# Local attention on eight cores: GpSimd's long instructions in halves and another order of calls

## What was changed

Three of GpSimd's instructions of 1024 columns are each issued as two of 512: the additions for queries and keys, and the product of the probabilities, whose second half (pairs 4 to 7) goes first. Their semaphores now count two for each tile, and TensorE turns each half of the probabilities as soon as that half is there. TensorE turns one half between the two halves of the scores, and the other right behind them, with the first feed-forward product after both. On GpSimd the tokens go ahead of the table. On ScalarE the first copy of turned probabilities goes ahead of the first GELU, the copy of the values ahead of the third, and the first softmax half ahead of the norms; the table loads become calls of their own at the same places. On VectorE the centering goes ahead of the sums, and the addition of the output ahead of the queries' norm.

```diff
                 def add_q(j):
                     if ATTENDS[j]:
                         pool.wait_ge(q["q_parts"], before(j) + 1)
-                        pool.tensor_tensor(qr[:], qr[:], t2[:], ALU.add).then_inc(q["q_added"], 1)
+                        for half in HEAD_HALVES:
+                            pool.tensor_tensor(qr[:, half], qr[:, half], t2[:, half], ALU.add).then_inc(q["q_added"], 1)
 
                 def add_k(j):
                     pool.wait_ge(q["k_parts"], j + 1)
-                    pool.tensor_tensor(kr[:], kr[:], t3[:], ALU.add).then_inc(q["k_added"], 1)
+                    for half in HEAD_HALVES:
+                        pool.tensor_tensor(kr[:, half], kr[:, half], t3[:, half], ALU.add).then_inc(q["k_added"], 1)
...
                         prh = pr[:].rearrange("p m f j -> p (m f) j")
-                        pool.tensor_tensor(prh, prh, rs[:].unsqueeze(2).broadcast_to([P, 2 * PAIRS, 64]), ALU.mult)\
-                            .then_inc(q["p_ready"], 1)
+                        for m in (PAIRS, 0):
+                            pool.tensor_tensor(prh[:, m:m + PAIRS], prh[:, m:m + PAIRS],
+                                               rs[:, m:m + PAIRS].unsqueeze(2).broadcast_to([P, PAIRS, 64]), ALU.mult)\
+                                .then_inc(q["p_ready"], 1)
...
                     tile(probabilities, i - 2)
-                    tile(table, i + 1)
                     tile(add_q, i)
                     tile(tokens, i + 1)
+                    tile(table, i + 1)
                     tile(add_k, i)
...
-                    pe.wait_ge(q["p_ready"], before(j) + 1)
+                    pe.wait_ge(q["p_ready"], 2 * before(j) + 2 - h)
...
                     tile(similar, i + 1, 0)
+                    tile(turn_p, i, 1)
                     tile(similar, i + 1, 1)
-                    tile(turn_p, i, 1)
+                    tile(turn_p, i, 0)
                     ff(ff_in, i, 0)
-                    tile(turn_p, i, 0)
                     tile(keys, i + 2)
...
                     ff(ff_shift, i - 1)
+                    tile(turned_p, i - 1, 1)
                     ff(ff_gelu, i - 1, 0)
-                    tile(turned_p, i - 1, 1)
                     tile(turned_p, i - 1, 0)
                     tile(squares, i + 1, 1)
                     ff(ff_gelu, i - 1, 1)
                     tile(key_halo, i + 1)
+                    tile(values, i)
                     ff(ff_gelu, i - 1, 2)
+                    ff(exp_set, i - 1)
                     tile(outputs, i - 1, 0)
                     tile(outputs, i - 1, 1)
+                    tile(softmax, i, 0)
                     tile(norms, i + 1)
-                    tile(softmax, i, 0)
-                    tile(values, i)
                     tile(softmax, i, 1)
...
                     tile(key_norm, i)
+                    ff(ff_center, i - 1)
                     tile(sums, i - 1)
-                    ff(ff_center, i - 1)
                     tile(query_parts, i + 1)
...
                     ff(ff_residual, i - 1)
+                    tile(add_output, i - 1)
                     tile(query_norm, i + 1)
-                    tile(add_output, i - 1)
```

More of the change, by code:

```diff
@@ L2000, in windowed_layers @@
         HALF = [slice(64 * e, 64 * e + 64) for e in range(2)]
+        HEAD_HALVES = [slice(0, INNER // 2), slice(INNER // 2, INNER)]
         heads = lambda t: t.rearrange("p (h d) -> p h d", d=DH)
@@ L2333, in ff_rstd, with gelu_set, exp_set @@
                     act.activation(fq[:, 0:n], fq[:, 0:n], ACT.Exp, scale=-0.5).then_inc(q["rstd"], 1)
+                def gelu_set(p):
                     act.preload_act_table_set(GELU)
+                def exp_set(p):
+                    act.preload_act_table_set(LN_EXP)
                 def ff_gelu(p, j):
@@ L2343, in ff_gelu @@
                        .then_inc(q["gelu"], 1)
-                    if j == NCH - 1:
-                        act.preload_act_table_set(LN_EXP)
                 act.preload_act_table_set(LN_EXP)
@@ L2368, in _ @@
                     ff(ff_rstd, i)
+                    ff(gelu_set, i)
             @block.vector
@@ L2402, in query_norm @@
                         dve.wait_ge(q["rnorm"], j + 1)
-                        dve.wait_ge(q["q_added"], before(j) + 1)
+                        dve.wait_ge(q["q_added"], 2 * before(j) + 2)
                         normed(qr, 0).then_inc(q["rotq"], 1)
@@ L2407, in key_norm @@
                     dve.wait_ge(q["rnorm"], j + 1)
-                    dve.wait_ge(q["k_added"], j + 1)
+                    dve.wait_ge(q["k_added"], 2 * j + 2)
                     normed(kr, HEADS).then_inc(q["rotk"], 1)
@@ L2439, in sums @@
                         dve.wait_ge(q["exp"], 2 * before(j) + 2)
-                        past(dve, "p_ready", before(j))
+                        past(dve, "p_ready", 2 * before(j))
                         own(dve.tensor_reduce(rs[:], pr[:].rearrange("p m f j -> p (m f) j"), AX_X, ALU.add))
```

## The program it belongs to

```python
def attn_layer(x, Wqkv, qs, ksc, Wo):
    qkv = x @ Wqkv
    q, k, v = jnp.split(qkv, 3, -1)          # 16 heads of 64, then sh(...)
    q = l2norm(q) * qs
    k = l2norm(k) * ksc
    q = q * cos * scale + rotate_half(q) * sin * scale
    k = k * cos * inv + rotate_half(k) * sin * inv
    out = local_attention(q, k, v)           # windows of 32, each sees itself and the one before
    return out @ Wo

def ffn_layer(x, g, bln, W1, b1, W2, b2):
    mu = x.mean(-1, keepdims=True)
    var = ((x - mu) ** 2).mean(-1, keepdims=True)
    xn = (x - mu) / jnp.sqrt(var + 1e-05) * g + bln
    a, gate = jnp.split(xn @ W1 + b1, 2, -1)
    return a * jax.nn.gelu(gate, approximate=False) @ W2 + b2

for i in range(6):
    x = attn_layer(shift_tokens(x), Wqkv[i], q_scale[i], k_scale[i], Wo[i]) + x
    x = ffn_layer(shift_tokens(x), ln_g[i], ln_b[i], W1[i], b1[i], W2[i], b2[i]) + x
```

## Baseline

| | us |
|---|---|
| median of 3 runs | 1487.03 |
| lowest and highest run | 1472.59, 1488.58 |
| the profiled execution | 1474.43 |
| its span (slowest core) | 1472.6 |

### Profiler output for the unedited kernel

The page is one execution under the profiler, slowest core; times in us unless marked ns, Lnnn a source line. Parts: engine busy times, 40 slices in busy tenths (PEclk is TensorE's granted clock), DMA queues, the critical chain, the costliest instruction groups (busy, mean ns, idle before and its releaser), DMA issues. The chain is left out here.

```text
span 1472.6 us, 58309 instructions; the slowest of 8 cores (1457.8 to 1472.6 us)
## 1 busy us (share of the span) xinstructions
PE 1176.2 (80%) x24870; PEld 873.6 (59%) x24870; DVE 1142.7 (78%) x2979; ACT 867.5 (59%) x1817; POOL 712.4 (48%) x686
## 2 busy tenths in 40 slices
PE   4246888888888889987875798998778888898885
PEld 2135666666676677766642466666556666665663
DVE  5888988999899998854234888897878888898761
ACT  5345555555566666563233477777667776776662
POOL 1436666666667676765111444443434444453420
PEclk9566787777889888998757899999999999999995
DMA  4000000000000000000032011131131131121010
GB/s 120 1 1 3 3 4 4 4 3 4 4 4 4 4 4 5 4 4 4 3 104 81 12 31 30 31 106 30 29 106 30 31 106 31 58 79 30 16 43 9
DMA packets 23379, 43.43 MB, mean 29 GB/s; under 512 B 4849, under 2 KB 15537, under 8 KB 22354
## 3 DMA queue, kind: packets, MB, share of 16 engines
q1 hardware_dynamic: 23122, 39.71, 9.1%
HBM read 22.27 MB, written 0.26 MB: 15 GB/s over the span
## 5 line engine op out<-in xcount | busy, mean ns | idle before, releaser
L2095 PE MATMUL ps<-layer_wqkv,xs 128*128 128x512 f32 x392 | 189.9, 615 | 20.1 <-DVE k_parts L2380 5.9
L1494 DVE TENSOR_TENSOR_SCAN ps<-small_consts,ps 128x64 f32<-128x64 f32 x512 | 150.1, 293 | 22.8 <-DVE rc_resets L1448 0.9
L634 POOL TENSOR_TENSOR rc_state_decayed<-rc_state,rc_p 128x256 f32<-128x256 f32 x128 | 91.9, 718 | 94.1 <-DVE rc_state L1509 92.8
L2079 POOL TENSOR_TENSOR pr<-pr,rs 128x1024 f32<-128x1024 f32 x32 | 60.9, 1902 | 133.0 <-DVE rs L2442 133.0
L2095 PEld LDWEIGHTS ps<-layer_wqkv,xs 128*128 128x128 f32 x392 | 71.6, 197 | 84.7 <-issue 83.8
L1481 DVE TENSOR_TENSOR ps<-rc_thresholds,ps 128x60 f32<-128x60 f32 x512 | 113.1, 221 | 10.5
L2291 ACT ACTIVATE pt<-ps 64x512 f32<-64x512 f32 x128 | 75.5, 590 | 60.9 <-PE ps L2160 58.6
L2052 POOL COPY xs<-xa 64x160 f32<-64x160 f32 x33 | 15.8, 478 | 175.8 <-PE ps L2095 107.1
L2073 POOL TENSOR_TENSOR kr<-kr,k_parts 128x1024 f32<-128x1024 f32 x33 | 77.7, 2355 | 41.7 <-DVE k_parts L2380 41.2
L2147 PE MATMUL ps<-kt,qt 64*32 64x64 f32 x4096 | 67.2, 222 | 32.1 <-ACT kt L2269 27.0
L2244 ACT ACTIVATE squares<-ps 128x1024 f32<-128x1024 f32 x65 | 66.6, 1024 | 43.9 <-PE ps L2095 43.0
(11 more groups left out here) (319 smaller groups left out, 3455.9 us busy)
## 6 DMA issues: line engine op xcount, KB each, us to landing
vs<-vs SPq DMA_DIRECT2D x33, 384.0 KB, 3.5
layer_wqkv<-in_wqkv SPq DMA_DIRECT2D x6, 1536.0 KB, 8.7
vs<-vs SPq DMA_DIRECT2D x32, 128.0 KB, 3.4
layer_wo_pairs<-in_wo SPq DMA_DIRECT2D x6, 512.0 KB, 8.8
layer_w<-in_w SPq DMA_DIRECT2D x6, 341.0 KB, 7.0
layer_w<-in_w SPq DMA_DIRECT2D x6, 192.0 KB, 6.2
x_stream<-in_x SPq DMA_DIRECT2D x4, 256.0 KB, 8.0
gate_wff<-in_L_attn_Wff SPq DMA_DIRECT2D x3, 256.0 KB, 3.2
```

The source lines that it names most:

```text
L634: return pool.tensor_tensor(out, x, y, ALU.mult)
L1494: dve.tensor_tensor_scan(links[:, to:to + SCAN], s.ratios, links[:, link(k):link(k) + SCAN], 0.0, ALU.mult, ALU.add).then_inc(q["resets"], 1)
L2095: ins = pe.matmul(ps[:, bank0 + m, :], xs[:, j % 2, HALO:HALO + TILE], wqkv[:, l % 2, col + 512 * m:col + 512 * m + 512], start=True, stop ...
```

## On the chip

Change in run time: +0.96%.

The changed kernel took 1501.63 us (median of 22 runs, 1484.37 to 1562.76) against 1485.29 us for the kernel before (22 runs). The ratio is 1.0096, with a 95% interval of 1.007 to 1.0122: about 1% slower.

A forecast was written before the change was run, and what follows sets the result against it. The prediction took VectorE (84% busy) and TensorE (87%) to share the limit, with GpSimd at 44%. Its terms, 13 + 6 - 3 = 16 us, led from 1487 to 1471 us, range 1449 to 1494 us.

The forecast's parts named there:

- GpSimd has time to spare, so its halves cost nothing: GpSimd, busy 44%: its halves cost nothing by themselves and pay where another engine waits for a long GpSimd instruction.
- One half of the probabilities turned between the scores: 13 us: TensorE and ScalarE: copies could start about 1 us earlier; 0.4 us counted for each of 32 tiles, 13 us gained.
- The layer norm's product: 6 us: VectorE: twelve wide products average 1310 ns, 10 us too much in all; halves and sums behind the centering gain 6 us.
- free one: VectorE: a layer norm's product that nothing stretches, taken as 444 ns against 1310 ns for the twelve wide ones.
- The output's addition ahead of the norm: 3 us against, 22 us at the worst: VectorE: queries' norm could come 0.7 us later, mostly taken up by TensorE's projection; 0.1 us a tile, 3 us lost.
- The way to the slower side that was named: Each step waits in full for VectorE's mixed product: 0.7 us for 32 tiles, 22 us, 1509 us; over 1% slower: 0.19.

## Looking back

### Why the prediction was wrong

**The main cause.** The kernel became 1.0% slower (ratio 1.0096, 1.007 to 1.0122) because, at six places of the last three layers, TensorE now stands idle for 2.4 to 2.6 us in one piece ahead of turning the keys (before: 0.8 to 1.0 us there and 0.8 us a little earlier), and the clock that is granted to it behind that falls to 1.2 GHz for a while: in 36 of 36 cases, where it was 13 of 48. With the wait filled by superfluous transposes, which start nothing earlier, the kernel took 0.9987 of the time before; with only the table put back ahead of the tokens, 1.0011. The wait comes from the order on GpSimd: its work on the table stood between the tokens, which wait for the feed-forward's result, and the keys' addition, which VectorE and TensorE wait for. That line alone, moved in the kernel before, made it 1.0069 of its time. The rest of the wait comes from VectorE's order: the queries' norm, now later, ran beside the keys' addition and stretched it from 2.50 to 3.49 us.

**What it adds up to.** A step is counted from one addition of the output to the next; a woven one has a feed-forward part in it, a plain one has none. With such a wait at its head, a plain step costs 21.8 to 22.0 us at a mean clock of 0.84 against 19.5 us with the wait filled, a woven one 23.6 us where the clock falls longest, against 21.2 us: up to 2.4 us each, 14 us for six. Not every one falls so long, and with the wait filled some still fall: over the last 18 steps the cores that never stood at 0.81 took 362 us, and 351 us with the wait filled, so the clock behind the waits is worth 11 us. The ratio says 14 us (0.0096 of about 1480 us). The fastest core of a run, which the 0.81 level should touch least, tells the same: over the runs behind the ratios it took 1469.3 us on average, 1459.5 us with the wait filled and 1458.5 us in the kernel before. So some 10 us are the falls behind the waits. The rest shows on the slowest cores only, and four cores of the profiled execution stood at 0.81; that this is the rest is likely and not shown. The delay itself, 19.5 against the 19.0 us of the kernel before in plain steps and 21.2 against 20.2 us in woven ones, is some 4 us in all; other woven steps, three of them 1.0 to 1.3 us shorter, make most of that good.

**GpSimd has time to spare, so its halves cost nothing.** For the halves that held: an addition takes 2.50 us in two halves against 2.35 us whole, and with all halves in place the kernel ran at the time before once the table was put back ahead of the tokens (1.0011), and also with the queries' norm put back ahead of the output's addition (1.0006). But the prediction's sum had no term at all for the order on GpSimd, with the table behind the tokens: an engine busy for 44% was taken to have room for it. That is the step that failed. In six steps GpSimd's calls are the chain itself: the trace of the kernel before has 68.7 us of its waits, in 6 pieces, for the feed-forward's result (core 2), and right behind such a wait nothing may stand ahead of the call that others need.

**One half of the probabilities turned between the scores: 13 us.** The copies did start earlier, 1.78 us behind the scores instead of 2.67 us, but the worth of it did not come. ScalarE then waits 0.51 us for the projected keys, and plain steps took 16.6 us where they took 16.1 to 17.2 us. The chain that ended last, over one plain step of the changed kernel (core 2, 874 to 891 us), shows why:

```profile
by line: PE ps L2100 32.9%; PE ps L2188 12.7%; PE ps L2152 12.5%; PE ps L2178 12.0%; PE ps L2125 11.9%; PE ps L2165 6.9%; ACT kt L2274 6.1%; ACT ot L2305 3.6%; issue 2.3%; ACTq L2273 0.1%; ACTq L2304 0.1%
```

TensorE's own work is 89% of it (32.9 + 12.7 + 12.5 + 12.0 + 11.9 + 6.9); a copy that is done sooner shortens nothing there. Counting 0.4 us for each tile was a second step that failed; over the first ten steps all parts of the change together brought nothing (181.0 and 181.1 us).

**The layer norm's product: 6 us.** Its duration fell further than said, from 1304 to 428 ns for each of twelve on core 2, 10.5 us of VectorE's time. (The prediction's "free one" of 444 ns has 170 columns instead of 256; the wide ones that met no long addition took 425 to 560 ns, so its sum stands.) In the kernel before the product was on the chain of one kind of woven step, which went from 21.4 to 20.1 us; the other kind went from 19.9 to 20.1 us. So the gain on VectorE was larger than counted, and only a part of it, 1.3 us in a few steps, reached the time, where the six waits ate it.

What stretched it shows when its start is put beside GpSimd's. Before, on core 2:

```profile
902.39 2.36 POOL L2069 TENSOR_TENSOR qr<-qr,q_parts 128x1024 f32<-128x1024 f32 x1
902.51 2.52 DVE L2461 TENSOR_TENSOR ff_values<-ff_values,ff_factors 128x256 f32<-128x256 f32 x1 [0.20 <-ACT ff_factors L2333]
```

In the changed kernel, on core 2:

```profile
897.90 0.42 DVE L2471 TENSOR_TENSOR ff_values<-ff_values,ff_factors 128x256 f32<-128x256 f32 x1
898.07 2.62 POOL L2071 TENSOR_TENSOR qr<-qr,q_parts 128x512 f32<-128x512 f32 x2 [0.23 <-DVE q_parts L2390]
```

Five of the twelve started 0.1 to 0.2 us behind the long addition and took 2.5 us. In the changed kernel most of them start just ahead of the halves, as here, and so are not held up at all: what brought 428 ns is when the product starts, not the halves. With the table put back ahead of the tokens, eight of the twelve started 0.1 us behind GpSimd's work on the table instead and took 0.91 us. What a half is worth shows in one place, of the kernel with the table and the norm put back, on core 0, where the product started 0.01 us behind a half and took 1.54 us:

```profile
1042.82 2.68 POOL L2071 TENSOR_TENSOR qr<-qr,q_parts 128x512 f32<-128x512 f32 x2 [4.55 <-DVE q_parts L2390]
1042.83 1.54 DVE L2471 TENSOR_TENSOR ff_values<-ff_values,ff_factors 128x256 f32<-128x256 f32 x1
```

In the Trainium skill, page "SBUF — State Buffer", section "SBUF: two separate sides", an instruction of VectorE with two inputs in SBUF and one of GpSimd that reads SBUF take a shared pair of ports in turn, each for the whole instruction, and the other blocks. The trace agrees: the same product took 2.52 us behind a long addition, 1.54 us behind a half and 0.42 us ahead of one, and the keys' addition took 3.49 us beside the queries' norm and 2.50 us alone. No run had the new orders with whole instructions, so what the halves bring as a part of the change is not measured.

**The output's addition ahead of the norm: 3 us against, 22 us at the worst.** The wait on VectorE did come, 66.0 us in all instead of 17.5 us, and the norm follows the mixed product's start 0.7 us later. But the kernel with this order and the table put back has the time before (1.0011), so the wait by itself cost nothing that is measured. The way to the slower side that was named was not the one taken; what was missed was the clock, which the prediction did not think of, though the trace of the kernel before showed 1.00 from 1160 to 1360 us, a thing to be lost.

**What stays open.** In the profiled execution of the changed kernel four of the eight cores (0, 1, 6 and 7) had a clock of 0.81 for some 157 us of the last layers, with woven steps of 23.4 us instead of 20.1 us; the kernel before had none there. Their last 18 steps took 372 to 376 us against 361 to 363 us on the other four, so they set the slowest core in part. Two cores had it in each of the three other kernels in which an order was moved, none in the one with the wait filled. In the timed runs, a pair of neighbouring cores had a mean clock at least 0.018 under the kernel's median in 12 of 22 of the changed kernel, 6 of 31 of the kernel before, and 12 of 42 of the four others. That hints that the whole change brings it on more often, but no run isolates a cause. In the Trainium skill, page "TensorE: Matmul & The Clock Gate", Part 1, a limit of peak current takes a whole die to 13/16 of the clock, 0.81. The level agrees with the trace; here it held two cores of a die and not the other two.

### What to carry to other kernels

- Behind a wait that many engines share, put the call that the chain needs first, also on an engine that is half idle; table, constants and other work ahead for later tiles belong before the wait, where they are free.
- Count idle time of TensorE at the clock that follows it, not only at its own length: here one stretch of 2.63 us, in place of two of 0.98 and 0.79 us, cost up to 2.4 us of slower work on top of a delay of 0.5 to 1 us. Where a wait can't be shortened, superfluous matmuls in it can be worth it: 96 transposes made the changed kernel 1.1% faster, which brought it back to the time of the kernel before and not under it.
- Before a copy or a sum is moved forward, look at the chain of that very step. If TensorE's work is 89% of it, there is nothing to gain but the rest.

### What was unexpected of the hardware

A single idle stretch of TensorE of 2.4 to 2.6 us, in a step in which it is busy for 17 of 22 us, was followed by 1.2 GHz at every place on the cores that were not at 0.81, 36 of 36. With 0.7 to 0.9 us at the same place it was 7 of 48, and with 1.5 to 1.7 us there and 0.8 us a little earlier 23 of 42. Across the kernels the median time at the lower clock went with the wait at the first place: 6.8 us for 0.89 us, 13.7 us for 0.98 to 1.40 us, 22.2 us for 1.67 us and 37.5 us for 2.63 us. In the Trainium skill, page "TensorE: Matmul & The Clock Gate", Part 1, "the default state is throttled, and activity releases the throttle"; the filled wait agrees with that, as more activity gave a higher clock and a shorter time. And work of GpSimd and VectorE that meet can be stretched on either side: the tokens' copy of 0.31 us took 1.24 us beside a norm, the addition of 2.50 us took 3.49 us.
